# Second layer's attention: four steps moved in the orders of VectorE, ScalarE and GpSimd

## The chip, the core and the metric

The kernel runs as one program on 1 core of a Trainium2 chip: TensorE (PE) for matmuls and transposes, VectorE (DVE), ScalarE (ACT), GpSimd (POOL), and SyncE (SP), which issues all DMAs. The metric is the device time of one execution in microseconds, the median of several runs.

## The reference

Four layers, each a gated cross-attention and a gated feed-forward, over x of 16 batches x 128 tokens x 256. Only the second layer's attention matters here:

```python
x = x + tanh(g_xattn[1]) * _L1_xattn_ref(_layernorm(x), ctx_2048, ...)

ln_out = _ln(hidden_states, ln_w, ln_b)
q = _ln(_fp8_linear_pertensor(ln_out, wq, wq_scale, q_in_scale).reshape(b, s, g, hpg, d), qln_w, qln_b)
k = _ln(_fp8_linear_pertensor(ln_out, wk, wk_scale, k_in_scale).reshape(b, s, g, d), kln_w, kln_b)
v = _fp8_linear_pertensor(ln_out, wv, wv_scale, v_in_scale).reshape(b, s, g, d)
core = _gqa(q, k, v)                      # softmax(q k^T * scale) v, 16 query heads on 8 key heads of 128
qx = _ln(_fp8_linear_pertensor(ln_out, wqx, wqx_scale, qx_in_scale)..., qxln_w, qxln_b)
kx, vx = split(einsum('bsi,oi->bso', cond, w_kv_x)); kx = _ln(kx, kxln_w, kxln_b)
xout = _gqa(qx, kx, vx)
catq = _div_clamp_fp8(concatenate([core, xout]), proj_smooth)   # rounded to fp8
return einsum('bsi,oi->bso', catq, wproj) * (proj_in_scale * proj_w_scale)
```

## The kernel before

The stage is the function `l1_attention`. Its work is cut into N = 128 units: 16 batches times 8, a unit being one batch, four query heads and two key heads with their values. Units with odd number in their group of four take their keys and values from the context (they are "cross"), the others from x. Four units (j = 0 to 3) add up to one output block of a batch; the first 64 units use one half of the weights, the last 64 the other half.

Every engine has a written-out order: a loop over steps s = 0 to 149, and in step s it works on several units at different stages, each a fixed number of steps behind. TensorE's loop (`tensor`, not touched) is, step by step: `project(s-13)`, `turn_x` (in some steps), `score(s-16)`, `values(s-18)`, `out_project(s-20)`, `turn_heads(s-15)`, `turn_probs(s-17)`. The engines wait for each other by counting semaphores only. One unit n goes through:

- TensorE `project` (L1619, L1625): queries, keys and values into two PSUM banks. ScalarE `raw` (L1727) copies them to SBUF, `square` (L1734) squares the six heads that are normed.
- VectorE `sum_squares` (L1862); GpSimd `statistics` (L1943 to L1953): six small operations, the second a power, give the inverse deviation of each head; VectorE `norm` (L1873) multiplies the heads by it.
- TensorE `turn_heads` (L1667) transposes the six heads; ScalarE `put_heads` (L1741, L1742) copies them out with their affine.
- TensorE `score` (L1634): four heads into one bank, `pscore`, of which there is one. VectorE `maximum` (L1884); ScalarE `exponent` (L1713), four activations; VectorE `sum_probs` (L1868) and the reciprocal (L1918); GpSimd multiplies the probabilities by it (L1988), called the scaling here.
- TensorE `turn_probs` (L1675); ScalarE `put_probs` (L1720); TensorE `values` (L1643).
- VectorE `smooth_out` (L1842), then the fp8 rounding of the output in `round_out`, parts 0 to 3 (L1355, L1357, L1359, L1361); GpSimd subtracts (L1995) into `CAT`; TensorE `out_project` (L1656); every fourth step VectorE adds the block to x (L1898).

`score(n)` waits for `exponent(n - 1)` (the bank), `turn_heads` for the norming, `turn_probs` for the scaling, `values` for `put_probs` and for the smoothing of the unit before.

Beside that, in steps 36 to 71, batches 9 to 15 of x are normed and rounded for the projections (AHEAD = 9 of them were done earlier): `norm_x`, `turn_x`, `put_xb`, four affines in two halves, on ScalarE (`affine_here`) and on GpSimd (`affine`, L1962), and the rounding in five parts on VectorE (`quantise_x`). This is called the x stretch. Steps 73 to 78 split the second half's projection weights into a rounded part (ScalarE, `fill_high`, L1518) and a remainder (VectorE, `fill_low`, L1525); steps 81 to 84 do the same for the output weights (ScalarE `fill_out_high`, L1782, and GpSimd `fill_out_low`, L1975; VectorE has it in steps 17 to 20). Every fourth step also splits a context block (`put_cx_high`, L1775, on ScalarE, and `put_cx_low`, L1969, on GpSimd). "Plain" is a step without x, weights, ramp or drain.

Of the kernel before, what the change touches and what calls it, by code (L numbers as in the profile page):

```python
# [82 lines left out]
def build(nc, A, out):  # L83
    ctx = ExitStack()
    with ctx:
# [14 lines left out]
        dve_own = Own(ctx.enter_context(nc.semaphore("dve_own")))  # L100
# [1368 lines left out]
        def l1_attention(ends, staged, ahead_stored, scratch):  # L1469
# [315 lines left out]
            def scalar(e):  # L1785
# [6 lines left out]
                put_cx_high(e, 0)  # L1792
                for s in range(END):
                    b, r = s // J, s % J
                    if 0 <= s - 17 < N:
                        exponent(e, s - 17)
                    if 0 <= s - 18 < N:
                        put_probs(e, s - 18)
                    if r == 2 and AHEAD <= b < B:
                        put_xb(e, b)  # L1800
                    if 0 <= s - 13 < N:
                        raw(e, s - 13)
                        square(e, s - 13)
                    if r == 3 and AHEAD <= b < B:
                        affine_here(e, b, 0)
                    if r == 0 and AHEAD < b <= B:
                        affine_here(e, b - 1, 1)
                    if 13 <= s and (s - 9) // NS < Q:
                        put_xq(e, (s - 9) // NS, (s - 9) % NS)
                    if r == 1 and 3 <= b < Q + 2:  # L1810
                        put_cx_high(e, b - 2)
                    if 0 <= s - 15 < N:
                        put_heads(e, s - 15)
                    if s in high_at:
                        fill_high(e, high_at[s])
                    if s in out_at:
                        fill_out_high(e, out_at[s])
# [46 lines left out]
            def sum_probs(e, n):  # L1864
                e.wait_ge(*s_exp(n + 1))
                if n >= 2:
                    e.wait_ge(*s_prob(n - 1))
                dve_own.did(e.tensor_reduce(rowsum[:, n % 2, :], PR[:, n % 2, :, :], AXX, ALU.add))  # L1868
                return dve_own.all()

            def norm(e, n):
                e.wait_ge(*s_rstd(n + 1))
# [14 lines left out]
            def vector(e):  # L1887
# [5 lines left out]
                for s in range(END):  # L1893
# [15 lines left out]
                    if 0 <= n < N and n % J == J - 1 and n >= N // 2:  # L1909
                        q, b = n // J, n // J % B  # L1910
                        e.wait_ge(*s_xadd(q + 1))
                        e.bn_stats(stats[:, b, :], X[:, b, :]).then_inc(bn.sem, 1)
                    summed = sum_probs(e, s - 17) if 0 <= s - 17 < N else None
                    if out:
                        round_out(e, s - 19, 1)
                    if summed:
                        e.wait_ge(*summed)
                        e.reciprocal(rowsum[:, (s - 17) % 2, :], rowsum[:, (s - 17) % 2, :]).then_inc(s_inv.sem, 1)  # L1918
                    if out:
                        round_out(e, s - 19, 2)  # L1920
                    if AHEAD <= (s - 5) // J < B:
                        quantise_x(e, (s - 5) // J, ((s - 5) % J, 4)[(s - 5) % J == 3])
                    if out:
                        round_out(e, s - 19, 3)
                    if 0 <= s - 16 < N:
                        maximum(e, s - 16)
                    if r == 3 and AHEAD <= (s - 7) // J < B:
                        quantise_x(e, (s - 7) // J, 3)
                    if s == 30:
# [2 lines left out]
                        norm_x(e, s // J)  # L1932
                    if s in low_at:
                        fill_low(e, low_at[s])
                    if 17 <= s < 21:
                        fill_out_low(e, s - 17)

# [40 lines left out]
            def gpsimd(e):  # L1978
# [2 lines left out]
                power_rows(e)  # L1981
                for s in range(END):
                    n, r = s - 17, s % J
                    if 0 <= s - 14 < N:
                        statistics(e, s - 14)
                    if 0 <= n < N:
                        e.wait_ge(*s_inv(n + 1))
                        e.tensor_tensor(PR[:, n % 2, :, :], PR[:, n % 2, :, :], bc(rowsum[:, n % 2, :], 2, P),  # L1988
                                        ALU.mult).then_inc(s_prob.sem, 1)
                    n = s - 19  # L1990
                    if 0 <= n < N:
                        e.wait_ge(*s_to(n + 1))
# [1249 lines left out]
```

## Time and profile before

| | |
|---|---|
| median of 3 runs | 2311.52 us (2309.24 to 2316.54) |
| span of the profiled execution | 2310.3 us |
| TensorE busy | 2128.1 us, 92% |
| VectorE busy | 1875.6 us, 81% |
| ScalarE busy | 1352.1 us, 59% |
| GpSimd busy | 1309.6 us, 57% |
| the changed stage | about 427 to 1279 us of the span |

The page of the profile gives shares of the whole span; this stage is a little over a third of it. A step is best told by an instruction that occurs once in it, such as the maximum. In a timeline, a length in brackets is the time for which the engine stood idle before the instruction, with what released it; an instruction that started and then was held up by another engine's access to SBUF shows as a longer one, not as idle time.

### The profile page before, as it was taken

Reading aid. Unit: us, or ns where it says so; the run is one execution under the profiler, and the core shown is the slowest. Engines: PE = TensorE matmul, PEld = TensorE weight load, DVE = VectorE, ACT = ScalarE, POOL = GpSimd, SP = SyncE. Lnnn points to the kernel's source line nnn. Section 1 sums busy time; section 2 is a strip of 40 time slices with the busy share of each in tenths; the row PEclk is TensorE's granted clock in tenths of the full one; section 3 lists DMA queues with packets and bytes.
Section 4 is the critical chain, followed back from the end, with each engine's and each line's share of the span. In section 5 each row is a group of like instructions: output and inputs, shape, how many; then the busy total and the mean of one; then the engine's idle time right before and its main releaser. Section 6 shows DMA issues by size and latency. Waiting matters only on the chain. (4 is left out here: it accounts for less than half of the span.)

```text
span 2310.3 us, 43817 instructions
## 1 busy us (share of the span) xinstructions
PE 2128.1 (92%) x14547; PEld 1779.1 (77%) x14554; DVE 1875.6 (81%) x3860; ACT 1352.1 (59%) x3406; POOL 1309.6 (57%) x1973
## 2 busy tenths in 40 slices
PE   5989999899999988999998899999899999669998
PEld 2368888789888877888887788888788888346666
DVE  5876677699999989999998677777687887687997
ACT  2223454688888877888886433333445455686775
POOL 4923344388999978999997211110244445555444
PEclk9999999999999999999999999999899999899999
DMA  4211021310000020000000400000100000002010
GB/s 136 85 40 73 37 91 51 112 51 15 15 17 15 20 87 15 19 17 15 19 8 1 129 26 21 22 28 1 67 8 9 6 8 1 1 1 72 29 36 20
DMA packets 39934, 82.41 MB, mean 36 GB/s; under 512 B 6048, under 2 KB 25824, under 8 KB 35776
## 3 DMA queue, kind: packets, MB, share of 16 engines
q1 hardware_dynamic: 39712, 79.60, 10.4%
q8 instruction: 120, 1.97, 0.4%
q14 instruction: 102, 0.84, 0.1%
HBM read 67.00 MB, written 12.58 MB: 34 GB/s over the span
## 5 line engine op out<-in xcount | busy, mean ns | idle before, releaser
L1619 PE MATMUL bank<-l_wr,l_xq 128*128 128x256 f32 (+1 forms) x1024 | 212.9, 350 | 2.2 <-ACT l_raw L1727 1.3
L1004 PE MATMUL bank<-m_xr,m_wgr 128*128 128x512 f32 x864 | 209.8, 391 | 0.4 <-DVE m_xr L1126 0.4
L1004 PEld LDWEIGHTS bank<-m_xr,m_wgr 128*128 128x128 f32 x864 | 157.6, 188 | 30.5 <-issue 0.7
L1945 POOL TENSOR_TENSOR l_tiny<-l_tiny,l_minus_half 128x6 f32<-128x6 f32 x128 | 174.7, 1365 | 10.7
L1741 ACT ACTIVATE xn_T<-bank,l_head_b,l_head_w 128x512 f32<-128x512 f32 x128 | 99.6, 778 | 127.9 <-PE bank L1667 127.9
L1619 PEld LDWEIGHTS bank<-l_wr,l_xq 128*128 128x128 f32 x1024 | 157.4, 190 | 19.5 <-issue 2.7
L922 POOL TENSOR_TENSOR m_wgr<-m_wg,m_wgr 128x512 fp32r<-128x512 f32 x18 | 23.3, 1292 | 260.3 <-ACT m_wgr L911 260.3
L1656 PE MATMUL bank<-l_wpr,l_cat 128*128 128x256 f32 x1024 | 166.9, 305 | 0.8 <-POOL l_cat L1995 0.8
L1634 PE MATMUL bank<-xn_T 128*128 128x128 f32 x1024 | 140.9, 281 | 19.6 <-ACT xn_T L1713 18.3
L1634 PEld LDWEIGHTS bank<-xn_T 128*128 128x128 f32 x1024 | 129.6, 193 | 33.1 <-issue 26.4
L1727 ACT COPY l_raw<-bank 128x512 f32<-128x512 f32 x256 | 140.2, 611 | 24.3 <-PE bank L1625 16.5
L1873 DVE TENSOR_TENSOR l_raw<-l_raw,l_tiny 128x768 f32<-128x768 f32 x128 | 152.6, 1192 | 1.6 <-POOL l_tiny L1953 1.6
L2326 POOL TENSOR_TENSOR l_pr<-l_pr,l_rowsum 128x512 f32<-128x512 f32 x64 | 67.3, 1051 | 152.3 <-DVE l_rowsum L2294 152.3
L1333 POOL TENSOR_SCALAR l_stage<-l_stage,l_means,l_full_scale 128x128 f32<-128x128 f32 x80 | 71.5, 904 | 142.9 <-DVE l_means L1320 142.9
L1995 POOL TENSOR_TENSOR l_cat<-l_yo,l_eo 128x512 fp32r<-128x512 bf16 x128 | 149.6, 1169 | 4.5 <-DVE l_yo L1361 3.1
L2837 ACT ACTIVATE l_pr<-bank,l_negmax 128x256 f32<-128x256 f32 x256 | 117.8, 473 | 51.2 <-DVE l_negmax L2869 50.3
L1713 ACT ACTIVATE xn_T<-bank,l_negmax 128x128 f32<-128x128 f32 x512 | 145.8, 377 | 2.6 <-DVE l_negmax L1884 2.6
L1656 PEld LDWEIGHTS bank<-l_wpr,l_cat 128*128 128x128 f32 x1024 | 140.0, 190 | 7.8 <-POOL l_cat L1995 1.2
L562 PE MATMUL bank<-m_xr,m_high 128*128 128x512 f32 x448 | 145.5, 406 | 0.2 <-DVE m_ht L749 0.2
L1988 POOL TENSOR_TENSOR xn_T<-xn_T,l_rowsum 128x512 f32<-128x512 f32 x128 | 137.5, 1074 | 12.9 <-DVE l_rowsum L1918 12.9
L1643 PE MATMUL bank<-xn_T,l_raw 128*128 128x256 f32 x512 | 132.8, 382 | 1.9 <-ACT xn_T L1720 1.9
L1062 ACT ACTIVATE m_sg<-bank 128x512 f32<-128x512 f32 x72 | 43.0, 597 | 152.6 <-PE bank L1004 152.6
(403 smaller groups left out, 6407.6 us busy)
## 6 DMA issues: line engine op xcount, KB each, us to landing
l_stage<-in_l_w SPq DMA_DIRECT2D x8, 1024.0 KB, 4.8
l_xs<-l_saved SPq DMA_DIRECT2D x25, 256.0 KB, 2.7
l_centred<-l_stage SPq DMA_DIRECT2D x6, 1024.0 KB, 4.1
l_stage<-l_centred SPq DMA_DIRECT2D x6, 1024.0 KB, 4.9
m_unsplit<-in_m_w SPq DMA_DIRECT2D x14, 384.0 KB, 3.4
m_wg<-in_m_gu SPq DMA_DIRECT2D x18, 256.0 KB, 2.7
x_norm<-in_ctxT_b SPq DMA_DIRECT2D x32, 128.0 KB, 2.0
l_stage<-in_l_wp SPq DMA_DIRECT2D x4, 1024.0 KB, 4.8
```

What stands on the lines that cost most here:

```text
L562: r = e.matmul(banks[2 * (n % 2) + half][:, :], weight[a][:, t, at:at + P], XR[:, b, k, g % 2, :], start=k == 0 and m == 0, stop=k == KT - ...
L1004: r = e.matmul(banks[2 * (n % 2) + half][:, :], WGR[:, u % 2, a, k, half, :], XR[:, b, k, cols], start=k == 0 and m == 0, stop=k == KT - 1 ...
L1619: r = e.matmul(to, XQ[:, q % 2, v, k, :], WR[:, j, part, k, h0 * P:h1 * P], start=k == 0 and part == 0, stop=k == KT - 1 and part == 1)
L1634: r = e.matmul(pscore[:, h * P:(h + 1) * P], QT[:, n % 2, h, :], QT[:, n % 2, 4 + h // 2, :], start=True, stop=True)
L1643: r = e.matmul(pout[:, 2 * x * P:2 * (x + 1) * P], RAW[:, n % 6, 6 + x, :], tok(PT[:, n % 2, 2 * x:2 * x + 2, :]), start=True, stop=True)
L1656: r = e.matmul(pacc[:, 0:D], CAT[:, n % 2, h, :], WPR[:, j, part, h, :], start=j == 0 and h == 0 and part == 0, stop=j == J - 1 and h == 3 ...
L1713: r = e.activation(PR[:, n % 2, h, :], pscore[:, h * P:(h + 1) * P], ACT.Exp, bias=negmax[:, n % 2, h:h + 1])
L1727: r = e.copy(tok(RAW[:, n % 6, 4 * m:4 * m + 4, :]), bank[:, :])
L1873: e.tensor_tensor(heads(n), heads(n), bc(tiny[:, n % 2, 3, :], 2, P), ALU.mult).then_inc(s_norm.sem, 1)
L1945: pool_own.did(e.tensor_tensor(r0, var, minus_half[:, :], ALU.pow))
L1988: e.tensor_tensor(PR[:, n % 2, :, :], PR[:, n % 2, :, :], bc(rowsum[:, n % 2, :], 2, P), ALU.mult).then_inc(s_prob.sem, 1)
L1995: e.tensor_tensor(tok(CAT[:, n % 2, :, :]), YO[:, n % 2, :], EO[:, :], ALU.subtract).then_inc(s_cat.sem, 1)
```

## The change

In ScalarE's loop `exponent` moves from the head of the step after the scores (unit s - 17) into the scores' own step (unit s - 16), behind the copies and squares and ahead of `put_heads`; so it also comes ahead of `fill_high` and `fill_out_high`. In VectorE's loop `maximum(s - 16)` moves from behind the rounding to right behind `norm` (and the block's statistics); `sum_probs` moves from there to the step's end, now for unit s - 16 and with the reciprocal in it, behind `norm_x` and `fill_low`; the reciprocal's place between the rounding's parts is dropped. In GpSimd's loop the scaling of unit s - 17 moves ahead of `statistics(s - 14)`. TensorE's and SyncE's loops are as before, and so are all operations, tiles and semaphores.

```diff
--- before.py
+++ after.py
@@ -1792,8 +1792,6 @@
                 put_cx_high(e, 0)
                 for s in range(END):
                     b, r = s // J, s % J
-                    if 0 <= s - 17 < N:
-                        exponent(e, s - 17)
                     if 0 <= s - 18 < N:
                         put_probs(e, s - 18)
                     if r == 2 and AHEAD <= b < B:
@@ -1809,6 +1807,8 @@
                         put_xq(e, (s - 9) // NS, (s - 9) % NS)
                     if r == 1 and 3 <= b < Q + 2:
                         put_cx_high(e, b - 2)
+                    if 0 <= s - 16 < N:
+                        exponent(e, s - 16)
                     if 0 <= s - 15 < N:
                         put_heads(e, s - 15)
                     if s in high_at:
@@ -1866,7 +1866,8 @@
                 if n >= 2:
                     e.wait_ge(*s_prob(n - 1))
                 dve_own.did(e.tensor_reduce(rowsum[:, n % 2, :], PR[:, n % 2, :, :], AXX, ALU.add))
-                return dve_own.all()
+                e.wait_ge(*dve_own.all())
+                e.reciprocal(rowsum[:, n % 2, :], rowsum[:, n % 2, :]).then_inc(s_inv.sem, 1)
 
             def norm(e, n):
                 e.wait_ge(*s_rstd(n + 1))
@@ -1910,20 +1911,15 @@
                         q, b = n // J, n // J % B
                         e.wait_ge(*s_xadd(q + 1))
                         e.bn_stats(stats[:, b, :], X[:, b, :]).then_inc(bn.sem, 1)
-                    summed = sum_probs(e, s - 17) if 0 <= s - 17 < N else None
+                    if 0 <= s - 16 < N:
+                        maximum(e, s - 16)
                     if out:
                         round_out(e, s - 19, 1)
-                    if summed:
-                        e.wait_ge(*summed)
-                        e.reciprocal(rowsum[:, (s - 17) % 2, :], rowsum[:, (s - 17) % 2, :]).then_inc(s_inv.sem, 1)
-                    if out:
                         round_out(e, s - 19, 2)
                     if AHEAD <= (s - 5) // J < B:
                         quantise_x(e, (s - 5) // J, ((s - 5) % J, 4)[(s - 5) % J == 3])
                     if out:
                         round_out(e, s - 19, 3)
-                    if 0 <= s - 16 < N:
-                        maximum(e, s - 16)
                     if r == 3 and AHEAD <= (s - 7) // J < B:
                         quantise_x(e, (s - 7) // J, 3)
                     if s == 30:
@@ -1932,6 +1928,8 @@
                         norm_x(e, s // J)
                     if s in low_at:
                         fill_low(e, low_at[s])
+                    if 0 <= s - 16 < N:
+                        sum_probs(e, s - 16)
                     if 17 <= s < 21:
                         fill_out_low(e, s - 17)
 
@@ -1981,12 +1979,12 @@
                 power_rows(e)
                 for s in range(END):
                     n, r = s - 17, s % J
-                    if 0 <= s - 14 < N:
-                        statistics(e, s - 14)
                     if 0 <= n < N:
                         e.wait_ge(*s_inv(n + 1))
                         e.tensor_tensor(PR[:, n % 2, :, :], PR[:, n % 2, :, :], bc(rowsum[:, n % 2, :], 2, P),
                                         ALU.mult).then_inc(s_prob.sem, 1)
+                    if 0 <= s - 14 < N:
+                        statistics(e, s - 14)
                     n = s - 19
                     if 0 <= n < N:
                         e.wait_ge(*s_to(n + 1))
```

## Rows read from the trace of the kernel before

**Rows 1.** Stretches: busy us of PE, PEld, DVE, ACT, POOL; clock, DMA

```profile
600.00:650.00 50.00, 47.23 (x320) 42.19 (x319) 47.72 (x90) 41.84 (x97) 46.20 (x72) 1.00 0.04 11
...
1050.00:1100.00 50.00, 49.94 (x337) 44.82 (x336) 47.00 (x86) 40.58 (x92) 45.14 (x70) 1.00 0.05 17
```

**Rows 2.** Timeline, maxima: start us, length us, engine, operation, [idle <-releaser]

```profile
665.83 0.69 DVE L1884 TENSOR_REDUCE l_negmax<-bank 128x4 f32<-128x512 f32 x1 [0.38 <-PE bank L1634]
...
691.96 0.69 DVE L1884 TENSOR_REDUCE l_negmax<-bank 128x4 f32<-128x512 f32 x1 [0.38 <-PE bank L1634]
...
813.51 0.68 DVE L1884 TENSOR_REDUCE l_negmax<-bank 128x4 f32<-128x512 f32 x1
...
863.03 0.68 DVE L1884 TENSOR_REDUCE l_negmax<-bank 128x4 f32<-128x512 f32 x1
...
1098.91 0.68 DVE L1884 TENSOR_REDUCE l_negmax<-bank 128x4 f32<-128x512 f32 x1
...
1123.46 0.68 DVE L1884 TENSOR_REDUCE l_negmax<-bank 128x4 f32<-128x512 f32 x1
```

**Rows 3.** Waits, 605 to 765 us: waiting <- for, us, times, longest

```profile
PE bank L1675 <- POOL xn_T L1988: 8.2, 18, 0.9
```

**Rows 4.** Timeline, GpSimd and the norming, a step with an affine

```profile
677.48 0.20 POOL L1943 TENSOR_SCALAR l_tiny<-l_ssq 128x6 f32<-128x6 f32 x1
...
680.17 1.04 POOL L1988 TENSOR_TENSOR xn_T<-xn_T,l_rowsum 128x512 f32<-128x512 f32 x1
...
681.17 1.21 POOL L1995 TENSOR_TENSOR l_cat<-l_yo,l_eo 128x512 fp32r<-128x512 bf16 x1
...
681.28 1.92 DVE L1873 TENSOR_TENSOR l_raw<-l_raw,l_tiny 128x768 f32<-128x768 f32 x1
...
682.37 1.59 POOL L1962 TENSOR_SCALAR l_yq<-xn_T,l_in_mul,l_in_add 128x128 bf16<-128x128 f32 x2
...
684.04 0.20 POOL L1943 TENSOR_SCALAR l_tiny<-l_ssq 128x6 f32<-128x6 f32 x1
```

**Rows 5.** Lines L1962 and L1873: ns shortest/middle/longest, first to last start

```profile
L1962 POOL TENSOR_SCALAR l_yq<-xn_T,l_in_mul,l_in_add x28: 447/454/1272, 597.1 to 761.9; 128x128 bf16<-128x128 f32 x28
...
L1873 DVE TENSOR_TENSOR l_raw<-l_raw,l_tiny x128: 939/950/1920, 443.1 to 1254.1; 128x768 f32<-128x768 f32 x128
```

**Rows 6.** Timeline, a plain step: statistics' first operation, rounding's first step

```profile
1120.66 1.04 POOL L1943 TENSOR_SCALAR l_tiny<-l_ssq 128x6 f32<-128x6 f32 x1 [0.44 <-DVE l_ssq L1862]
...
1122.47 0.28 DVE L1357 TENSOR_SCALAR l_eo<-l_yo 128x512 uint16<-128x512 uint16 x1
```

**Rows 7.** Waits, 940 to 1240 us

```profile
PEld bank L1675 <- POOL xn_T L1988: 6.0, 28, 0.3
...
POOL l_tiny L1943 <- DVE l_ssq L1862: 5.2, 12, 0.4
```

**Rows 8.** Timeline, the weight change: split, scores, remainder

```profile
816.80 1.90 ACT L1518 CAST l_wr<-l_stage 128x2048 fp32r<-128x2048 f32 x1
...
819.88 1.13 PE L1634 MATMUL bank<-xn_T 128*128 128x128 f32 x8 [1.39 <-ACT xn_T L1713]
...
830.19 2.28 DVE L1525 TENSOR_TENSOR l_wr<-l_stage,l_wr 128x2048 fp32r<-128x2048 f32 x1
```

**Rows 9.** Waits, 810 to 915 us

```profile
PE bank L1675 <- POOL xn_T L1988: 9.7, 5, 2.3
...
PE bank L1634 <- ACT xn_T L1713: 8.1, 6, 1.9
```

**Rows 10.** Timeline, the drain

```profile
1263.03 1.14 ACT L1713 ACTIVATE xn_T<-bank,l_negmax 128x128 f32<-128x128 f32 x4
...
1264.32 1.13 PE L1634 MATMUL bank<-xn_T 128*128 128x128 f32 x8 [2.01 <-ACT xn_T L1713]
```

**Rows 11.** Waits, 1240 to 1300 us

```profile
PE bank L1634 <- ACT xn_T L1713: 5.5, 3, 2.0
```

**Rows 12.** Timeline, the ramp

```profile
455.82 2.05 PE L1634 MATMUL bank<-xn_T 128*128 128x128 f32 x8 [3.52 <-ACT xn_T L1713]
```

## Prediction, made before the changed kernel was seen

> **What bounds the kernel now.** The page comes first: TensorE is its busiest engine by far, so the question is where TensorE is not busy, and whether the changed stage has any of that. The table by stretches gives the stage's two faces [rows 1]: around 1050 us TensorE is busy 49.94 of 50 us, around 600 us only 47.23, with VectorE and GpSimd at 47.72 and 46.20. Then I marked the steps by the maximum's starts in the timeline [rows 2], one per step, and counted in fours because the work repeats every four steps. A plain four takes 24.55 us (1098.91 to 1123.46), 6.14 a step, with TensorE full. A four in which the second round of x is also normed and rounded takes 26.13 (665.83 to 691.96): 1.58 more, for about 26 steps, so 6.5 fours and 10.3 us in all. The six steps in which the second half's weights are split take 49.52 (813.51 to 863.03) where plain ones take 6 x 6.14 = 36.8: 12.7 us over. Nothing else in this stage is worth more than its ramp and its drain. All that the edit can win is so about 10 + 13 + some 6 us of 2311, and in the plain fours there is nearly nothing to win.
>
> Who holds TensorE there, by the waits: in the x stretch the turning of the probabilities (L1675) waits 8.2 us for GpSimd's scaling (L1988) [rows 3]; in the weight change the scores (L1634) wait 8.1 us for the exponentials before them and L1675 waits 9.7 us for the scaling [rows 9]; in the drain the scores wait 5.5 us for the exponentials [rows 11], and in the ramp 3.52 us at once [rows 12].
>
> **The change part by part.** No instruction is added or removed; four are moved in their engines' orders, and with them the waits in front of them. None of the four issues a DMA, and SP's loop is as before; its weight loads wait for VectorE's and GpSimd's remainders, which keep their places behind the rounding, so I cost them at nothing.
>
> *Scaling first on GpSimd.* It now runs at the head of a step, on sums that the step before has finished, instead of behind the six small operations of the statistics, which take 677.48 to 680.17, 2.69 us [rows 4]. So the waits of L1675 for it go: TensorE turns the probabilities at the step's end, some 3 us after the scaling can be done. But GpSimd's load does not fall. Its step in the x stretch runs without a gap from 677.48 to 684.04, 6.56 us: statistics 2.69, scaling 1.00, subtraction (L1995) 1.20, affine 1.67. The affine is two operations of 0.454 [rows 5], so 0.76 of the 1.67 is waiting: VectorE's norming, 1.92 long here against 0.95 in the middle of its 128 times [rows 5], was held until the subtraction ended and then held the affine. Each step pays once for the norming. After the change the statistics' first operation comes right at the norming, behind the sum of squares, and pays there: as at 1120.66, 1.04 us instead of 0.20 [rows 6]. New sum: 2.69 + 0.84 + 1.00 + 1.20 + 0.91 = 6.64, against 6.56. So GpSimd stays the bound of the x stretch, and TensorE's wait moves from the probabilities to the heads, which need the norming. I take +0.3 us per four, +2 in all. Lower end: TensorE becomes the bound, -10.3. Upper end: the norming is paid a second time (0.95) in the two steps of four that have an affine, 6.5 x 1.9 = +12.
>
> That two of VectorE's and GpSimd's operations exclude each other is seen in the rows: the norming (two inputs in SBUF) was twice as long beside the subtraction. The Trainium skill, SBUF — State Buffer, section "Who interferes with whom", states it as a lock that whoever starts first keeps for the whole instruction, taken by a VectorE operation with two SBUF inputs or in a two-port mode, never by a reduction; the trace agrees. It speaks against this change where the scaling runs late, since the first rounding and the norming, not the sum of squares, then stand beside it.
>
> *Exponentials ahead of the heads' copies, maximum behind the norming.* The maximum needs the scores of its own step; in a plain four it now starts when they end. VectorE then has three steps of the rounding before it comes to the sum and waits for the exponentials, 1.14 us for four heads [rows 10]. Those three and the inverse took 0.99 us, from 1122.47 to the maximum at 1123.46 [rows 2, 6], so about 0.2 us of the exponentials stays open. All of VectorE's work in a plain step is 47.00 / 50 x 6.14 = 5.77 us, lock waits in it [rows 1]; with the 0.2 its ring (maximum, exponentials, sum, inverse, smoothing, squares, first rounding, norming, next maximum) is 5.97, under 6.14. Queued behind the new wait are the sum and then the whole next step of VectorE; TensorE meets that first at the heads' turn, which needs the norming and stands over 1 us behind the scores (L1643 and L1656 lie between). So in plain fours the wait costs nothing while the ring is under 6.14; if ACT is late with the exponentials by more than 0.17, VectorE is what TensorE waits for. On ACT the exponentials are moved past the copies and squares of the unit that TensorE has just projected (in the x stretch past an affine too); these run while scores and maximum are made, and ACT is busy only 40.58 of 50 us [rows 1]. What it wins there is little: the weight loads of L1675 wait 6.0 us for the scaling in 300 us [rows 7], and hardly any of that stops TensorE. I take -1.5 for 17 plain fours, ends -4 and +5 (the upper: GpSimd has only 5.2 us of waiting in those 300 [rows 7], 0.11 a step).
>
> *Weight change.* ACT's split of a weight slot (1.90 us) now stands behind the exponentials instead of in front: at 819.88 the scores waited 1.39 us for just that [rows 8]. Those waits, 8.1 us, go [rows 9]. The waits of L1675 for the scaling, 9.7, go too. What is late next: VectorE's remainder (2.28 us, four times, [rows 8]) now stands in front of the sum, and while it runs GpSimd gets no SBUF. GpSimd's plain step has 6.14 - 0.11 = 6.03 of work, so a step with a remainder needs 8.3, and four of them 4 x 2.2 = 8.7 over plain; with about 1 of that in slack, 7.7 of the 12.7 stay. Gain 5; ends -9 (half as much stays) and +1 (all of it, and the split delays the probabilities' copies as well). The later four steps in which GpSimd splits the output weights keep their load: 0.
>
> *Drain and ramp.* Without projections between, the ring heads' copies, exponentials, scores is open: when the copies are done the exponentials start, 1263.03 to 1264.17, and the scores come at 1264.32, after 2.01 us of waiting [rows 10]. With the exponentials done before the copies, 1.14 falls out in each of three such steps, and the last maximum comes before the rounding, some 0.6: -4, of 5.5 us waited there; ends -5.5 and -2. In the ramp the scores wait 3.52 at 455.82 [rows 12]. A table load in front of the first exponentials stays, but splits of the output weights leave their front, and the sum's wait delays VectorE's remainders: -1.5, ends -3.5 (all of it) and +1.
>
> **The sum.** +2 - 1.5 - 5 + 0 - 4 - 1.5 = -10 us. The profiled execution's span is 2310.3, 1.2 below the median 2311.52 of the runs, which themselves go from 2309.24 to 2316.54; the differences are the span's and go onto the median: 2301.5.
>
> **The rivals.** (1) *The waits only move.* The x stretch pays 7 more because norming, subtraction and scaling line up one behind the other, the weight change gives 2 and the plain fours nothing: 2311.5 + 7 - 2 - 5 = 2311. For it: the 6.64 against 6.56 above; GpSimd without a gap. Against it: the waits in the weight change and drain hang on one exponential each, and that one moves. (2) *TensorE becomes the bound of the x stretch too*: -10.3 instead of +2, 2289. For it: the 8.2 us of waits are all on the scaling, which gets 3 us of room. Against it: GpSimd's load. (3) *Slower: GpSimd's lock waits decide the plain fours.* The scaling starts only after the sum, late; the first rounding stands behind it, the norming behind that, the statistics' first operation behind the norming. Place: every step from 490 to 1240 us. It decides from 0.11 us of new lock wait per step on, the slack of [rows 7]; with 0.26, 0.15 x 68 steps = +10, the x stretch +1 per four, +6.5, and only drain and ramp won back, -5.5: 2322.5; [rows 6] shows the first sign of it, 0.84 us in one step of the kernel before. The rule of the Trainium skill named above (SBUF — State Buffer: the loser stands still for the whole instruction) is the way in which it would come.
>
> **How the numbers follow.** Forecast, 2301.5 (between 2296 and 2308): 0.50. Rival 1, within 2305 to 2316: 0.25. Rival 2: 0.08. Rival 3: 0.17. What can be told from no change here is about 0.3%, 6.9 us: below 2304.6 counts as faster, above 2318.4 as slower. Of the forecast four fifths lie below 2304.6: faster 0.40 + 0.08 = 0.48, same 0.10 + 0.25 = 0.35, slower 0.17. The range, 2292 to 2319, leaves out most of rivals 2 and 3, 0.2 together, and takes in the ends of the unknown costs as far as they partly cancel.
>
> **What would show it.** Right: no wait of the scores for exponentials left in the weight change and only the table load's in the ramp; six steps there of about 44.5 instead of 49.5; L1675 waiting for nothing; the x four at 26 to 26.7, with TensorE waiting at the heads' turn for the norming; plain four 24.4 to 24.6; scores in the drain some 1.1 sooner each. Wrong: an x four under 25.3 (rival 2), a plain four over 24.8 with the first rounding or the norming at double length (rival 3), or new waits of the values for the probabilities' copies of over 4 us in the weight change.

## The result, and the profile after

The changed kernel takes 2279.64 us (median of 4 runs, 2276.29 to 2281.11) against 2314.03 for the kernel before on the same chip: a ratio of 0.9857, 95% interval 0.9836 to 0.9879. It is faster, by more than the range of the prediction allowed. The profiled spans are 2310.3 and 2277.8, 32.5 us apart.

| | before | after |
|---|---|---|
| span | 2310.3 | 2277.8 |
| TensorE busy | 2128.1 | 2110.0 |
| VectorE busy | 1875.6 | 1866.6 |
| ScalarE busy | 1352.1 | 1353.1 |
| GpSimd busy | 1309.6 | 1301.7 |
| first to last maximum of the stage | 816.71 | 783.88 |

The engines do the same work; what went is time in which they waited. Measured from maximum to maximum, stage by stage, with the prediction's terms beside it:

| stage (steps) | before | after | difference | predicted |
|---|---|---|---|---|
| ahead of the first maximum (step 16) | 449.81 | 449.02 | -0.8 | none |
| ramp (16 to 24) | 52.31 | 51.74 | -0.6 | -1.5 |
| plain fours (24 to 40, 68 to 72, 88 to 140) | 441.96 | 424.90 | -17.1 | -1.5 |
| x stretch (40 to 68) | 182.55 | 180.17 | -2.4 | +2 |
| weight change (72 to 80) | 61.83 | 55.20 | -6.6 | -5 |
| output weights (80 to 88) | 57.77 | 56.48 | -1.3 | 0 |
| drain (140 to 143) | 20.28 | 15.38 | -4.9 | -4 |
| sum at the last maximum | | | -33.6 | -10 |

The 0.8 us ahead of the first maximum are no work of the change: no moved instruction has run by then, and in the runs below, alike up to that point, the first maximum starts anywhere between 447.40 and 450.31 us. Of the 33.6 us 1.1 are given back behind the stage. Half of the gain lies where the prediction saw "nearly nothing to win". These maxima of the kernel after, in the timeline (start us, length us, engine, operation), correspond to [rows 2]: an x four of 26.01 (673.16 to 699.17), the six steps of the weight change, 43.76 (804.82 to 848.58), a plain four of 23.64 (1076.24 to 1099.88):

```profile
673.16 0.68 DVE L1885 TENSOR_REDUCE l_negmax<-bank 128x4 f32<-128x512 f32 x1
...
699.17 0.68 DVE L1885 TENSOR_REDUCE l_negmax<-bank 128x4 f32<-128x512 f32 x1
...
804.82 0.68 DVE L1885 TENSOR_REDUCE l_negmax<-bank 128x4 f32<-128x512 f32 x1
...
848.58 0.68 DVE L1885 TENSOR_REDUCE l_negmax<-bank 128x4 f32<-128x512 f32 x1
...
1076.24 0.67 DVE L1885 TENSOR_REDUCE l_negmax<-bank 128x4 f32<-128x512 f32 x1
...
1099.88 0.67 DVE L1885 TENSOR_REDUCE l_negmax<-bank 128x4 f32<-128x512 f32 x1
```

The same two stretches as [rows 1], busy us of PE, PEld, DVE, ACT, POOL, of the kernel after:

```profile
600.00:650.00 50.00, 47.85 (x322) 42.96 (x321) 49.44 (x93) 42.23 (x99) 46.00 (x73) 1.00 0.04 14
...
1050.00:1100.00 50.00, 50.00 (x349) 46.50 (x348) 47.43 (x90) 42.24 (x95) 45.87 (x70) 1.00 0.06 17
```

In the plain stretch the busy time of matmuls has nothing to tell: 49.94 before, 50.00 now. The number of matmul records in 50 us (337 and 349, 3.6% more) and the weight loads' busy time (44.82 and 46.50, 3.7% more) show it: the four is 3.7% shorter.

**Where the plain four lost its time.** A closed chain of links across engines, called a ring here, is in the timeline of the kernel before, in a step that projects from x:

```profile
1100.11 0.82 PE L1667 MATMUL bank<-ident,l_raw 128*128 128x128 f32 x6
...
1100.97 0.78 ACT L1741 ACTIVATE xn_T<-bank,l_head_b,l_head_w 128x512 f32<-128x512 f32 x1 [1.11 <-PE bank L1667]
...
1101.64 0.56 ACT L1742 ACTIVATE xn_T<-bank,l_head_b,l_head_w 128x256 f32<-128x256 f32 x1
...
1102.09 1.14 ACT L1713 ACTIVATE xn_T<-bank,l_negmax 128x128 f32<-128x128 f32 x4
...
1103.38 1.13 PE L1634 MATMUL bank<-xn_T 128*128 128x128 f32 x8
...
1106.16 0.82 PE L1667 MATMUL bank<-ident,l_raw 128*128 128x128 f32 x6
```

ScalarE stands idle for 1.11 us until the heads are turned; 0.86 after their turn began it copies (1.12 until the exponentials start), makes the exponentials of the unit before (1.14), and 0.15 later the scores start; 2.78 behind them, after values and out projection, comes the next heads' turn. 0.86 + 1.12 + 1.14 + 0.15 + 2.78 = 6.05, and the heads' turns are 6.05 apart: each link begins when the one before ends, so this ring can set the step, and the runs below that cut TensorE's other wait and that make the ring longer show that it does. TensorE's own work fits in between: it turns the probabilities 0.84 us behind the heads (0.66 in the kernel after, where it waits for nothing) and comes to the scores with hardly a wait left, so that each single wait looks small. In the kernel after the exponentials come before the copies and no longer stand between them and the scores:

```profile
1100.13 0.82 PE L1667 MATMUL bank<-ident,l_raw 128*128 128x128 f32 x6
1100.58 1.14 ACT L1713 ACTIVATE xn_T<-bank,l_negmax 128x128 f32<-128x128 f32 x4 [0.71 <-DVE l_negmax L1885]
...
1101.60 0.80 ACT L1741 ACTIVATE xn_T<-bank,l_head_b,l_head_w 128x512 f32<-128x512 f32 x1
...
1103.10 1.06 PE L1634 MATMUL bank<-xn_T 128*128 128x128 f32 x8
...
1105.82 0.82 PE L1667 MATMUL bank<-ident,l_raw 128*128 128x128 f32 x6
```

The step is 5.69. A step that projects from the context goes from 6.22 to 6.10 (1106.16 to 1112.38 before, 1105.82 to 1111.92 after). Two of each make 0.96, about the 0.92 by which the four is shorter (24.55 to 23.63).

In the x stretch the waits (who <- for whom: us, times, longest; 605 to 745 us) show that TensorE's wait of [rows 3] has moved from the probabilities to the heads, for the norming:

```profile
PEld bank L1667 <- DVE l_raw L1874: 8.0, 10, 0.8
PE bank L1667 <- DVE l_raw L1874: 5.9, 10, 0.6
...
PEld bank L1675 <- POOL xn_T L1984: 2.2, 8, 0.3
```

And the norming is late because GpSimd's scaling holds it, as the timeline shows: 1.79 us long instead of 0.95, with the first of the statistics held behind it in turn.

```profile
664.38 1.09 POOL L1984 TENSOR_TENSOR xn_T<-xn_T,l_rowsum 128x512 f32<-128x512 f32 x1
...
664.49 1.79 DVE L1874 TENSOR_TENSOR l_raw<-l_raw,l_tiny 128x768 f32<-128x768 f32 x1
...
665.55 0.79 POOL L1941 TENSOR_SCALAR l_tiny<-l_ssq 128x6 f32<-128x6 f32 x1
```

### The profile page after: what moved, and what is told of

The parts are those of the page before. It is cut to its first block and busy times, and to the rows that moved or that the text cites. A ratio compares the mean times of both kernels' runs of the same rounds, so it can differ in the third digit from the quotient of the medians.

```text
span 2277.8 us, 43824 instructions
## 1 busy us (share of the span) xinstructions
PE 2110.0 (93%) x14554; PEld 1775.3 (78%) x14554; DVE 1866.6 (82%) x3860; ACT 1353.1 (59%) x3406; POOL 1301.7 (57%) x1973
## 5 line engine op out<-in xcount | busy, mean ns | idle before, releaser
L922 POOL TENSOR_TENSOR m_wgr<-m_wg,m_wgr 128x512 fp32r<-128x512 f32 x18 | 23.3, 1297 | 260.9 <-ACT m_wgr L911 260.9
L1874 DVE TENSOR_TENSOR l_raw<-l_raw,l_tiny 128x768 f32<-128x768 f32 x128 | 164.3, 1284 | 1.6 <-POOL l_tiny L1951 1.6
L1727 ACT COPY l_raw<-bank 128x512 f32<-128x512 f32 x256 | 138.1, 594 | 31.8 <-PE bank L1625 24.6
L1984 POOL TENSOR_TENSOR xn_T<-xn_T,l_rowsum 128x512 f32<-128x512 f32 x128 | 146.8, 1147 | 5.9 <-DVE l_rowsum L1870 5.9
L1634 PE MATMUL bank<-xn_T 128*128 128x128 f32 x1024 | 136.1, 276 | 6.6 <-ACT xn_T L1742 6.6
L2206 ACT ACTIVATE l_pr<-l_sm,l_negmax 128x128 f32<-128x128 f32 x256 | 99.6, 391 | 50.8 <-DVE l_negmax L2288 50.6
```

Of the source, the lines that this page charges most:

```text
L1634: r = e.matmul(pscore[:, h * P:(h + 1) * P], QT[:, n % 2, h, :], QT[:, n % 2, 4 + h // 2, :], start=True, stop=True)
L1727: r = e.copy(tok(RAW[:, n % 6, 4 * m:4 * m + 4, :]), bank[:, :])
L1874: e.tensor_tensor(heads(n), heads(n), bc(tiny[:, n % 2, 3, :], 2, P), ALU.mult).then_inc(s_norm.sem, 1)
```

## The experiments

Times of a "four" below are taken in the plain stretch from one heads' turn to the fourth behind it, on TensorE: before 24.55, after 23.63. All ratios are against the kernel before, run beside them.

**Each move alone, and the change with one move taken back.** First the exponentials alone (with the maximum they wait for), in the kernel before:

```diff
-                    if 0 <= s - 17 < N:
-                        exponent(e, s - 17)
...
+                    if 0 <= s - 16 < N:
+                        exponent(e, s - 16)
                     if 0 <= s - 15 < N:
                         put_heads(e, s - 15)
...
+                    if 0 <= s - 16 < N:
+                        maximum(e, s - 16)
                     if out:
                         round_out(e, s - 19, 1)
```

> The kernel before with only the maximum behind the norming and the exponentials ahead of the heads' copies; the sum, the inverse and the scaling stay where they were. Theory A (TensorE stood by tenths of a microsecond at two handovers in every plain step, scores behind exponentials and probabilities behind the scaling; its busy share does not show it): the scores' share goes, 0.09 in two steps and 0.04 in all four, so a plain four of 24.2 instead of 24.55; the drain some 4 us shorter; in all about 2299. Rival L (the gain is in lock waits between VectorE and GpSimd): a plain four of 24.5, only the drain and the weight change gain, about 2305. Rival S (the scaling's place alone is the gain): a plain four of 24.5 too.

Then the scaling alone, in the kernel before:

```diff
                     n, r = s - 17, s % J
-                    if 0 <= s - 14 < N:
-                        statistics(e, s - 14)
                     if 0 <= n < N:
                         e.wait_ge(*s_inv(n + 1))
...
+                    if 0 <= s - 14 < N:
+                        statistics(e, s - 14)
```

> The kernel before with only GpSimd's scaling ahead of its statistics. Theory A: the scaling waits for an inverse that comes in the middle of VectorE's step, and the statistics behind it come later, so the norming and the heads' turn are late: plain four of 25 or more, slower than before by 10 to 30 us. Rival S: the probabilities' wait goes, plain four of 24.0, about 2300. Rival L: it depends on the locks alone, between 24.2 and 24.6.

The changed kernel with the statistics ahead of the scaling again (the diff above backwards):

> The changed kernel with GpSimd's statistics ahead of the scaling again, as before the change. Theory A: the probabilities wait for the scaling again, 0.09 at the turn and 0.05 behind it in each step, so a plain four of 24.2 instead of 23.63, and about 2290. Rival L: the locks decide, and the scaling's place changes which operation waits but not how long: 23.6, about 2281. Rival S: all of it is lost, 24.5.

The changed kernel with the exponentials behind the heads' copies:

```diff
-                    if 0 <= s - 16 < N:
-                        exponent(e, s - 16)
                     if 0 <= s - 15 < N:
                         put_heads(e, s - 15)
+                    if 0 <= s - 16 < N:
+                        exponent(e, s - 16)
```

> The changed kernel with the exponentials behind the heads' copies instead of ahead of them, in the same step. Theory A: the scores wait for exponentials again where the projection is short, a plain four of 24.0 instead of 23.63, the drain 3.5 us longer, about 2290. Rival L and rival S: 23.6 in a plain four, only the drain longer, about 2283.

| kernel | us | ratio, interval | four |
|---|---|---|---|
| exponentials alone | 2373.50 | 1.0272 [1.0257, 1.0288] | 26.07 |
| scaling alone | 2388.19 | 1.0338 [1.0322, 1.0353] | 27.73 |
| changed, statistics first | 2382.06 | 1.0316 [1.0294, 1.0337] | 26.95 |
| changed, exponentials behind the copies | 2374.85 | 1.0293 [1.0262, 1.0323] | 27.17 |

All four are 62 to 77 us slower than the kernel before (2311.56 beside them), although each removes one of its waits or keeps most of the change. Only for the scaling alone had one of the theories a loss, of 10 to 30 us; the other three runs were expected to be faster than the kernel before or level with it, and all theories missed them. The waits (1060 to 1200 us) tell who is late. With the exponentials alone VectorE comes to the maximum early and waits for the scores, and the sum behind it, and so the scaling, are late for TensorE:

```profile
DVE l_negmax L1884 <- PE bank L1634: 13.8, 22, 0.7
PEld bank L1675 <- POOL xn_T L1988: 13.6, 21, 0.7
PE bank L1675 <- POOL xn_T L1988: 8.6, 21, 0.5
```

With the scaling alone GpSimd waits at the head of its step for a sum that VectorE makes in the middle of the step, and the statistics stand behind that wait:

```profile
POOL xn_T L1986 <- DVE l_rowsum L1918: 30.0, 20, 2.1
...
PE bank L1675 <- POOL xn_T L1986: 17.0, 21, 0.9
```

With the statistics first, in the changed kernel, the scaling comes behind them and is late for TensorE again, by more than in the kernel before:

```profile
PE bank L1675 <- POOL xn_T L1986: 13.1, 21, 0.9
```

With the exponentials behind the copies VectorE waits for them at its step's end, and the next step's smoothing and squares stand behind that:

```profile
DVE l_rowsum L1868 <- ACT xn_T L1713: 33.6, 21, 1.7
ACT l_sq L1734 <- DVE l_ssq L1862: 22.8, 21, 1.3
```

So the moves belong together. As I read the waits, which is not tested link by link: the maximum comes early so that the exponentials can; the sum goes to the step's end, where the rounding covers the exponentials; and the scaling can go first because its sum is then ready.

**The sum's place taken back.** The changed kernel with sum and inverse back in the middle of the next step:

```diff
-                    if 0 <= s - 16 < N:
-                        sum_probs(e, s - 16)
...
                     if 0 <= s - 16 < N:
                         maximum(e, s - 16)
+                    summed = sum_probs(e, s - 17) if 0 <= s - 17 < N else None
                     if out:
                         round_out(e, s - 19, 1)
+                    if summed:
+                        e.wait_ge(*summed)
+                        e.reciprocal(rowsum[:, (s - 17) % 2, :], rowsum[:, (s - 17) % 2, :]).then_inc(s_inv.sem, 1)
```

> The changed kernel with sum and inverse back in the middle of the next step, the third move taken back alone; the scaling stays first on GpSimd. Theory R (one step's ring: scores, maximum, exponentials, sum, inverse, scaling, statistics, norming, heads' turn, scores): the scaling at the head of GpSimd's step then waits for a sum that comes in the middle of VectorE's, and the statistics behind it wait too, so the plain four is 27 to 28 us, as in the run where only the scaling was moved (27.73), and the kernel some 3% slower than before. Rival: the sum's place is worth nothing by itself, and the plain four stays at 23.4 to 24.

2459.44 us, 1.0631 [1.0601, 1.0661], four 30.08. The sign is that of the ring theory, its 27 to 28 is too low. The same waits as with the scaling alone, longer (1060 to 1200 us):

```profile
POOL xn_T L1986 <- DVE l_rowsum L1920: 41.0, 19, 2.7
...
PE bank L1675 <- POOL xn_T L1986: 27.2, 19, 1.5
```

**The two handovers, one at a time.** In the kernel before, TensorE's wait for the scaling is taken out by turning the probabilities undivided, so the result lacks the division. GpSimd makes the same product into an unused tile, and the exponentials two units later wait for it (that line is not shown):

```diff
-                e.wait_ge(*s_prob(n + 1))
+                e.wait_ge(*s_exp(n + 1))
...
-                        e.tensor_tensor(PR[:, n % 2, :, :], PR[:, n % 2, :, :], bc(rowsum[:, n % 2, :], 2, P),
+                        e.tensor_tensor(SCALED, PR[:, n % 2, :, :], bc(rowsum[:, n % 2, :], 2, P),
```

> The kernel before, with the turn of the probabilities (L1671) waiting for the exponentials instead of GpSimd's scaling, so it turns probabilities that are not divided by their sums; GpSimd still makes the same product, into an unused tile, so its load is the same. The division is left out of the result. Theory A (in the plain fours TensorE loses tenths at two handovers of each step, for the scaling and for the exponentials): the first of the two goes, the spacing from the heads' turn to the probabilities' turn falls from 0.77 to some 0.67, and the plain four goes from 24.55 to some 24.0 us; the x stretch loses its waits of L1675 but keeps GpSimd's load. Rival B (the plain fours are set by VectorE's and GpSimd's load, TensorE only follows): the plain four stays at 24.4 to 24.6.

2299.65 us, 0.9940 [0.9919, 0.9960], four 24.33. It lies between the theories: the wait is worth 0.22 per four, not 0.55, and the run shows which steps it set. Heads' turns of this run, in the timeline:

```profile
1107.25 0.82 PE L1668 MATMUL bank<-ident,l_raw 128*128 128x128 f32 x6
...
1113.30 0.82 PE L1668 MATMUL bank<-ident,l_raw 128*128 128x128 f32 x6
...
1119.41 0.82 PE L1668 MATMUL bank<-ident,l_raw 128*128 128x128 f32 x6
```

The step from x is still 6.05 long, the ring; the one from the context has gone from 6.22 to 6.11, the changed kernel's length. Then the exponentials are moved as well, so that both waits are gone while GpSimd's order is that of before (the diffs of the first run and of this one together):

> The kernel before with the exponentials ahead of the heads' copies and the maximum behind the norming, as in the change, but with sum, inverse and scaling where they were; and the probabilities turned undivided, with no wait for the scaling, whose product goes to an unused tile. The division is left out of the result. Theory A (two handovers): both waits of TensorE are gone without any change to GpSimd's order, so the plain four is that of the kernel after or a little less, 23.3 to 23.8 us. The ring theory (exponentials moved alone were slow because the sum, behind the maximum, made the scaling late): with the scaling cut out of TensorE's path the 26.07 of that run falls to the same 23.3 to 23.8. Rival B (load of VectorE and GpSimd, or the maximum's new place on VectorE): it stays at 25 or above.

2288.34 us, 0.9889 [0.9869, 0.9910], four 24.08 in most of the stretch. Just behind the weight change it is faster:

```profile
918.82 0.82 PE L1668 MATMUL bank<-ident,l_raw 128*128 128x128 f32 x6
...
942.40 0.82 PE L1668 MATMUL bank<-ident,l_raw 128*128 128x128 f32 x6
...
966.00 0.82 PE L1668 MATMUL bank<-ident,l_raw 128*128 128x128 f32 x6
...
990.09 0.82 PE L1668 MATMUL bank<-ident,l_raw 128*128 128x128 f32 x6
```

23.58, 23.60, then 24.09. So TensorE without the two waits runs at 23.6, which is the changed kernel's four, until VectorE and GpSimd, in this order slower than that, have used up their lead; from then on the out projection waits for GpSimd's subtraction (waits, 1060 to 1200 us):

```profile
PEld bank L1657 <- POOL l_cat L1997: 3.8, 6, 0.6
```

As I read it, removing that limit is part of what scaling first and the sum at the end bring: 24.08 to 23.63. The run was expected at 23.3 to 23.8, so the theory holds for TensorE and misses the second limit.

**The ring made longer.** The kernel before with one more activation of 0.25 us in each unit's exponentials, on an engine that waits over 1 us in each step:

```diff
+                e.activation(SCALED[:, n % 2, :], pscore[:, 0:P], ACT.Exp, bias=negmax[:, n % 2, 0:1])
                 for h in range(4):
```

> The kernel before with a fifth activation in each unit's exponentials, of the first head into an unused tile, ahead of the four: 0.25 us more on ScalarE ((1.14 - 0.39) / 3 by the timeline), which waits over 1 us in each step. Ring theory (in the two steps of four that project from x, heads' turn, copies, exponentials, scores and the next heads' turn close a ring of 6.05 us, and it is the ring that sets them): these two steps grow by 0.25 each, the two from the context have 0.25 us left between exponentials and scores and grow by nothing, so the plain four goes from 24.55 to 25.0 to 25.1. Rival (TensorE at its own pace, as its busy share and the prediction have it): 24.55 to 24.6, unchanged.

2329.70 us, 1.0069 [1.0048, 1.0089], four 25.21. Heads' turns:

```profile
1099.89 0.82 PE L1668 MATMUL bank<-ident,l_raw 128*128 128x128 f32 x6
...
1106.19 0.82 PE L1668 MATMUL bank<-ident,l_raw 128*128 128x128 f32 x6
...
1112.49 0.82 PE L1668 MATMUL bank<-ident,l_raw 128*128 128x128 f32 x6
```

Every step is now 6.30 = 6.05 + 0.25, also those from the context, which had been 6.22: the ring has the same length there and now is the longer. The four grows by 0.66 where 0.5 was expected, since 0.17 and not 0.25 was free in those steps. That TensorE's own pace bounds the plain four of the kernel before is refuted.

**What bounds the x stretch.** The changed kernel with one of GpSimd's two affine steps on ScalarE:

```diff
                         affine_here(e, b, 0)
+                        affine_here(e, b, 2)
...
-                    if r == 3 and AHEAD <= s // J < B:
-                        affine(e, s // J, 2)
```

> The changed kernel with one of the two GpSimd affine steps of x (two operations of 128 x 128 in every fourth step of the x stretch) given to ScalarE, which is busy 42 of 50 us there. Theory G (GpSimd's load sets the x stretch, as the prediction said): GpSimd loses some 0.9 to 1.6 us per four, the x four falls from 26.0 to 24.6 to 25.2, and the kernel gains 5 to 8 us. Rival V (VectorE, busy 49.4 of 50 us there, sets it): the x four stays at 25.8 to 26.1 and the time within 2 us.

2275.69 us, 0.9838 [0.9819, 0.9857], x four 25.29 in most of the stretch: it fell as the load theory has it, though to just above its 24.6 to 25.2. Then the other as well:

```diff
                         affine_here(e, b - 1, 1)
+                        affine_here(e, b - 1, 3)
...
-                    if r == 0 and AHEAD < s // J <= B:
-                        affine(e, s // J - 1, 3)
```

> The changed kernel with both of GpSimd's affine steps of x on ScalarE, where the run before moved one (x four 26.0 to 25.3). Theory G (GpSimd's load and its locks with VectorE set the x stretch): the second gives as much again, x four 24.4 to 24.8, kernel 4 to 6 us below the run with one moved, near 2270. Rival A (ScalarE, 44.5 of 50 us busy with one, becomes late with the exponentials, 0.96 us behind two more affines): x four 25.2 or above, kernel at 2275 or slower.

2274.89 us, 0.9838 [0.9823, 0.9852], x four 24.86. This lies between the theories: the four is shorter again, but the 4 to 6 us expected of the whole kernel did not come. Now ScalarE is late with the heads' copies, behind its two affines and the exponentials (waits, 605 to 745 us):

```profile
PEld bank L1634 <- ACT xn_T L1742: 6.2, 11, 0.8
...
PE bank L1634 <- ACT xn_T L1742: 3.1, 5, 0.6
```

So the two affines go to the end of ScalarE's step:

```diff
                         put_heads(e, s - 15)
+                    if r == 3 and AHEAD <= b < B:
+                        affine_here(e, b, 2)
+                    if r == 0 and AHEAD < b <= B:
+                        affine_here(e, b - 1, 3)
```

> The changed kernel with GpSimd's two affine steps of x on ScalarE, now behind the heads' copies, at the end of its step. In the run that had them ahead of the exponentials TensorE's scores waited 9.3 us in 140 for the heads' copies. Theory H (ScalarE's 0.96 us ahead of exponentials and copies is what is left): the waits go, x four 24.86 to 24.2 to 24.5, kernel 2 to 4 us below that run, near 2272. Rival (the affines' lateness then delays VectorE's rounding, or the next step's copies of the probabilities): x four 24.9 or above, no gain.

2269.93 us, 0.9828 [0.9795, 0.9861], x four 24.21 on TensorE, as expected; one of its four runs took 2283.46, which makes the interval wide. The weight loads are busy 46.04 of 50 us here too, near the 46.50 of the plain stretch:

```profile
600.00:650.00 50.00, 49.85 (x344) 46.04 (x344) 48.14 (x97) 47.38 (x112) 45.96 (x67) 1.00 0.05 17
```

Steps 40 to 68 take 170.28 us against 180.17 in the changed kernel, and the span is 2267.7, 10.1 less. By the spans this is the best version; the intervals of the two ratios overlap. GpSimd's load was the limit, with the lock waits that it puts into VectorE's 49.44: over steps 40 to 68 the 28 normings take 41.6 us in the changed kernel and 30.7 in this one.

**The weight change.** The changed kernel with the sum ahead of VectorE's remainder:

```diff
+                    if 0 <= s - 16 < N:
+                        sum_probs(e, s - 16)
                     if s in low_at:
                         fill_low(e, low_at[s])
-                    if 0 <= s - 16 < N:
-                        sum_probs(e, s - 16)
```

> The changed kernel with the sum ahead of VectorE's remainder of a weight slot instead of behind it (only four steps of the weight change differ). Theory V (as the prediction had it, the 2.28 us remainder itself, in VectorE's order and with GpSimd shut out meanwhile, is what is left of the weight change): the six steps stay at 43 to 44.5 us, the time within 1 us of the changed kernel. Rival S (the remainder hurts because the sum, and so the scaling, comes 2.28 us late): the six steps fall by 3 us or more, to 41 or below.

2283.78 us, 0.9878 [0.9857, 0.9898]; the six steps take 46.97 instead of 43.76. Both theories missed: the six steps are 3.2 us longer, where one had them unchanged and the other 3 shorter. (Of the whole kernel the intervals overlap.) VectorE now waits for the exponentials in front of the remainder, up to 2.1 us at a time, where the remainder had covered that (waits, 795 to 850 us), and the next smoothing is late for the values:

```profile
PE bank L1643 <- DVE l_yo L1842: 5.1, 3, 2.4
...
DVE l_rowsum L1868 <- ACT xn_T L1713: 3.9, 8, 2.1
```

## Why the prediction was wrong, and where it was right

Faster was the likeliest case (0.48) and is right; the time, 2301.5 and range 2292 to 2319, is not. Without the plain fours, and without what was there at the first maximum, the terms of the table add up to -15.8, where -8.5 was forecast, so the direction did not hang on the plain fours alone.

**The step that failed** is the first: "in the plain fours there is nearly nothing to win", and the -1.5 (ends -4 and +5) that follows from it. Measured: -0.92 per four in the middle of the stretch, -17.1 in all 18 fours (17 were reckoned). It rested on TensorE's 49.94 busy of 50 us. That share counts modelled ends of matmuls, and a wait of tenths disappears in it. The runs show what stood in its place: two handovers, points at which TensorE takes over another engine's result, cost 0.11 for the scaling in steps from the context (undivided probabilities: 24.55 to 24.33) and some 0.36 for the exponentials in steps from x (the rest, to 23.6). The ring could have been read: the prediction describes it for the drain as "open", and never laid it against a plain step, where the same links add up to 6.05 of 6.05. The waits of that stretch had one row that points there, of the kernel before (1060 to 1200 us), and it was passed over since ScalarE is not the bound:

```profile
ACT xn_T L1741 <- PE bank L1667: 24.7, 23, 1.2
```

ScalarE, "busy only 40.58 of 50 us", sits in the ring with every microsecond that it works between the heads' turn and the scores; the fifth exponential shows it. The Trainium skill, Perfetto Trace Analysis, section "Identifying the Most-Contended Engine", says that matmul busy time is not a good measure of how close a kernel is to roofline, as matmuls are pipelined, and points, among other things, to the busy share of weight loads; the trace agrees: PEld went from 44.82 to 46.50 where PE went from 49.94 to 50.00.

**VectorE's ring** after the change, worked out as 5.97 a step with 0.2 of the exponentials open: the sum waits for the exponentials 5.2 us in 24 steps, 0.22 each, as worked out. The step is 5.91, a little under that ring, and the ring was compared with 6.14, which was itself the wrong floor.

```profile
DVE l_rowsum L1868 <- ACT xn_T L1713: 5.2, 24, 0.2
```

**The x stretch**, +2: the bound is right, the sign and size of the term are not. GpSimd is the bound (the four is 26.0 with all its affines, 25.3 with half of them, 24.9 with none, and 24.2 with ScalarE's order mended too), TensorE's wait moved to the heads' turn, and the norming is what it waits for. But the four is 25.7 to 26.1, not 26.43; the term measured -2.4. The stretch table over steps 40 to 68, before and after, shows why:

```profile
600.51:783.06 182.55, 172.73 (x1160) 154.37 (x1160) 175.36 (x329) 151.56 (x347) 168.59 (x259) 1.00 0.05 15
...
595.42:775.59 180.17, 172.40 (x1165) 155.01 (x1164) 177.82 (x329) 151.82 (x348) 166.17 (x258) 1.00 0.05 15
```

GpSimd stands idle for 14.0 us in both, so the stretch is shorter by as much as GpSimd's load fell, 2.4, where the prediction had it rise. The statistics' first operation was to pay 0.84 in every such step; it grew by 3.6 us in 28 steps, as the short length still occurs (660.59, 0.20). The affines fell by 4.2, and the seven context splits on GpSimd, which the prediction had not reckoned, by 4.7 (10.2 to 5.5); the scaling and the rest grew by some 3.

**The weight change**, -5 with six steps of 44.5: measured 43.76. The scores' waits for the exponentials are gone as forecast. The six steps stay 8.3 us over plain ones of 5.91, where 7.7 over plain ones of 6.14 were reckoned. TensorE's longest waits there are now those of the values, 2.6 us for the probabilities' copies, the sign that the prediction named but under its limit of 4 us, and 2.3 for the smoothing (waits, 790 to 850 us):

```profile
PE bank L1643 <- ACT xn_T L1720: 2.6, 4, 1.1
```

The prediction held the remainder "in front of the sum" for what is late next; the run with the sum ahead of it shows that this is the better place, since the remainder covers the exponentials. How much of the 8.3 the remainder itself makes, no run shows.

**Output weights** (0, measured -1.3) and **drain** (-4, measured -4.9) are near in size. The **ramp** (-1.5) measured -0.6; the table load stays there as forecast, and behind it the scores' wait for the exponentials (3.52 us at once) has become one of 2.50 for the heads' copies. In the drain the scores wait for the copies alone (timeline; [rows 10] before):

```profile
1223.84 1.14 ACT L1713 ACTIVATE xn_T<-bank,l_negmax 128x128 f32<-128x128 f32 x4 [2.88 <-DVE l_negmax L1885]
...
1226.15 1.16 PE L1634 MATMUL bank<-xn_T 128*128 128x128 f32 x8 [1.55 <-ACT xn_T L1742]
```

**The rivals.** Waits that only move (2311) fell. TensorE as the bound of the x stretch (2289) fell for this kernel, and came true in the last version. GpSimd's lock waits as the bound of the plain fours (2322.5) fell: the four is 23.64 and not over 24.8, and the norming's middle length is 946 ns of 128, 950 before. Its "first sign", 1.04 instead of 0.20 in [rows 6], was no sign: the source views give a middle of 992 ns for that operation before and 990 after, so in the plain steps it had been paid all along. This is the line after (shortest/middle/longest):

```profile
L1941 POOL TENSOR_SCALAR l_tiny<-l_ssq x128: 199/990/1037, 435.6 to 1222.3; 128x6 f32<-128x6 f32 x128
```

What stays open is why the plain four of the changed kernel with the sum in the middle is 30.08 and not 27 to 28; the chain of waits there was read and not tested.

## What to carry to other kernels

When an engine looks full, follow the links between two occurrences of one instruction (start to start, across engines): if each begins when the one before ends, the ring may be the bound, however full or idle its engines look. Making one link longer tells: here 0.25 us more in one link made each step 6.30 instead of 6.05. In a software pipeline the orders of several engines may have to change at once; here the exponentials or the scaling alone, and the change with any one of its parts taken back, cost 60 us or more against the kernel before, and all parts together gave 34. What stands in front of a wait may be its cover: moving the waiting step forward can uncover it.

## What the runs showed that was not expected

- 0.25 us on an engine that is idle over 1 us a step cost 0.66 us per four: idle time of an engine inside a ring is not slack.
- A handover to TensorE costs more than the wait: the scores started 0.15 us after the exponentials' end, and from scores to values it took 0.96 us behind such a wait (1103.38 to 1104.34) and 0.89 without one (1103.10 to 1103.99 after).
- The maximum is no safe mark of a step: with undivided probabilities, from 914 to 985 us, fours of maxima took some 23.63 us while fours of heads' turns took 24.33, so VectorE was catching up. Marks belong on the engine whose pace is asked for.
- The lock between VectorE and GpSimd works both ways within a microsecond: the norming, begun 0.11 us behind the scaling, took 1.79 us, and the statistics' first operation behind it 0.79 instead of 0.20.
